# GpSimd subtracts the row maximum head by head with tensor-scalar instructions

**Trace summary.** How to read it: one execution, slowest core, us unless ns; L and a number is a source line. 1 busy time by engine, 2 the same in 40 slices (tenths; PEclk the granted TensorE clock), 3 DMA queues, 4 the chain that set the end, 5 groups by cost and what they waited for, 6 DMA issues and landing times.

```text
span 52.4 us, 1155 instructions; the slowest of 8 cores (51.0 to 52.4 us)
## 1 busy us (share of the span) xinstructions
PE 46.7 (89%) x381; PEld 35.9 (68%) x381; DVE 38.1 (73%) x178; ACT 28.9 (55%) x68; POOL 23.8 (45%) x38
## 2 busy tenths in 40 slices
PE   3994999999999999999999949999997999988910
PEld 1330659977787668877778738897766989967900
DVE  1898732339998899999899964156999699887020
ACT  4600265407695693894789847249448829065200
POOL 4970402304957093589998289900034400190000
DMA  0698899994000000000000000000000000001001
GB/s 0 119 138 195 222 308 268 316 318 176 4 6 0 0 13 0 0 0 0 0 0 13 0 0 0 0 0 6 0 0 0 0 0 0 13 0 31 25 0 50
DMA packets 1158, 2.91 MB, mean 56 GB/s; under 512 B 128, under 2 KB 512, under 8 KB 1152
## 3 DMA queue, kind: packets, MB, share of 16 engines
q1 hardware_dynamic: 1152, 2.84, 20.1%
HBM read 2.70 MB, written 0.13 MB: 54 GB/s over the span
## 4 chain that ended last, share of the span: by engine, by line
PE 64%; DVE 15%; DMA 8%; ACT 5%; issue 3%; SPq 1%; DVEq 0%
PE ps_t L441 12%; DMA front_sb<-front 8%; PE ps_o L458 7%; PE ps_s L425 7%; PE ps_chain L552 7%; DVE sco L885 3%; DVE sco L878 3%; ACT L732 2%; PE ps_w L361 2%; PE ps_o L537 2%; PE ps_chain L389 2%; PE ps_chain L386 2%; PE ps_s L402 2%; PE ps_w L537 2%; PE ps_w L425 2%
## 5 line engine op out<-in xcount | busy, mean ns | idle before, releaser
L298 POOL TENSOR_TENSOR sco<-sco,mx 128x512 f32<-128x512 f32 (+1 forms) x11 | 10.2, 933 | 6.6 <-DVE mx L878 6.6
L701 ACT ACTIVATE prob<-ps_t 128x512 f32<-128x512 f32 (+1 forms) x18 | 9.5, 549 | 3.2 <-PE ps_t L441 3.0
L441 PE MATMUL ps_t<-ident,sco 128*128 128x128 f32 x64 | 9.8, 281 | 0.1
L878 DVE CUSTOM_DVE_ANT_0 sco<-ps_s,mid_sb 128x256 f32<-128x256 f32 x22 | 8.2, 418 | 1.2 <-PE ps_w L425 0.8
L441 PEld LDWEIGHTS ps_t<-ident,sco 128*128 128x128 f32 x64 | 6.9, 141 | 1.6 <-issue 0.8
L316 POOL TENSOR_TENSOR gate_up_low<-gate_up_t,gate_up_high 128x512 fp32r<-128x512 f32 (+1 forms) x5 | 5.8, 1175 | 1.3 <-ACT gate_up_high L720 1.3
L357 PE MATMUL ps_s<-zeros 128*128 128x512 bf16 x10 | 4.9, 632 | 0.9 <-POOL zeros L276 0.9
L885 DVE TENSOR_SCALAR sco<-sco,mx 128x256 f32<-128x256 f32 x9 | 5.2, 610 | 0.0
L458 PE MATMUL ps_o<-prob,v_ext 128*32 128x128 f32 x128 | 5.1, 276 | 0.0
L324 POOL TENSOR_TENSOR hid_w<-hid,e_w 128x256 f32<-128x256 f32 x4 | 2.6, 670 | 5.1 <-DVE hid L1007 5.1
L552 PE MATMUL ps_chain<-down_t,hid_t 128*128 128x128 f32 x36 | 4.9, 275 | 0.0
(11 more groups left out here) (142 smaller groups left out, 103.0 us busy)
## 6 DMA issues: line engine op xcount, KB each, us to landing
gate_up_t<-w_gate_up SPq DMA_DIRECT2D x1, 768.0 KB, 9.7
down_t<-w_down SPq DMA_DIRECT2D x1, 576.0 KB, 10.7
mid_sb<-middle SPq DMA_DIRECT2D x1, 528.0 KB, 7.2
gate_up_t<-w_gate_up SPq DMA_DIRECT2D x1, 384.0 KB, 8.4
front_sb<-front SPq DMA_DIRECT2D x1, 257.0 KB, 4.0
x_in<-x SPq DMA_DIRECT2D x1, 128.0 KB, 2.5
out<-y_sb SPq DMA_DIRECT2D x2, 64.0 KB, 1.9
```

The source lines that it names most:

```text
L298: nc.gpsimd.tensor_tensor(sco[:, u, at], sco[:, u, at], mx[:, u, at].unsqueeze(2).to_broadcast([P, len(heads), S]), ALU.subtract).then_inc ...
L441: last = nc.tensor.transpose(ps_t[u % 2][:, at:at + P], sco[:, u, n, k * P:(k + 1) * P], ident[:])
L701: last = nc.scalar.activation(prob[:, u, at].rearrange("p n k s -> p (n k s)"), ps_t[u % 2][:, at.start * S:at.stop * S], ACT.Exp, scale=sign)
L878: nc.vector.tensor_tensor_reduce(out=sco[:, u, n, :], in0=score_banks[u % 3][:, n * S:(n + 1) * S], in1=mask_sb[:, t, :], scale=1.0, scala ...
```

**Old kernel.**

- time, median of 3 runs: 54.06 us
- profiled execution, span of its slowest core (core 5): 52.4 us
- spans of its 8 cores: 51.0 to 52.4 us
- TensorE (PE) busy: 46.7 us, 89% of the span
- VectorE (DVE) busy: 38.1 us, 73%
- ScalarE (ACT) busy: 28.9 us, 55%
- GpSimd (POOL) busy: 23.8 us, 45%
- granted TensorE clock, all cores: 1.000

**Computes.**

```python
qh = _split(q @ w_q.T + b_q)          # 16 heads of 8 features
kh = _split(k @ w_k.T + b_k)
vh = _split(v @ w_v.T + b_v)
scores = jnp.einsum('bhtd,bhsd->bhts', qh, kh) * scale + mask
attn = jax.nn.softmax(scores, axis=-1)
out = jnp.einsum('bhts,bhsd->bhtd', attn, vh)
...
return out @ w_o.T + b_o
```

**Patch.** GpSimd's function `shift` does one tensor-scalar instruction for each head of a unit that it has, with the head's maximum as a per-partition scalar. Before, it did one tensor-tensor instruction for all its heads of the unit, with the maxima broadcast along the keys. Each instruction now waits for the maximum of its own head; the semaphore is raised by the last one, as before once for each unit.

```diff
             def shift(u):
-                heads = shifted_heads("P", u)
-                at = slice(heads[0], heads[-1] + 1)
-                pool.wait_ge(maxed, maxed_before(u, heads[-1]))
-                nc.gpsimd.tensor_tensor(sco[:, u, at], sco[:, u, at], mx[:, u, at].unsqueeze(2).to_broadcast([P, len(heads), S]),
-                                        ALU.subtract).then_inc(shifted["P"], 1)
+
+                for n in shifted_heads("P", u):
+                    pool.wait_ge(maxed, maxed_before(u, n))
+                    last = nc.gpsimd.tensor_scalar(sco[:, u, n, :], sco[:, u, n, :], mx[:, u, n:n + 1], None, ALU.subtract)
+                last.then_inc(shifted["P"], 1)
```

**Effect.** Slower: a run takes 6.8% more time than it did.

With the change the kernel takes 58.79 us (median of 5 executions, 57.29 to 58.84 us); the kernel before, over 5 executions, took 56.70 us (53.78 to 57.77 us). The ratio is 1.068, with a 95% interval of 1.048 to 1.088: slower. The ratio compares only executions that lie within 1.5% of the fastest of their kernel and in which neither die was over 1% slower than the other (53.78 and 54.06 us before, 57.29 and 58.07 us after, in which two and four cores still had a lower clock), which is why it is larger than that of the two medians.

A forecast was written before the change was run, and what follows sets the result against it. The prediction took TensorE, then VectorE from 25.9 to 31.0 us, to bound the attention stretch, with GpSimd delaying VectorE. It summed 54.06 - 0.35 = 53.7 us, 8 times in 10 between 52.8 and 54.9 us.

The forecast's parts named there:

- TensorE sets the pace, GpSimd's subtraction is off the path: Attention stretch: waits stay on TensorE up to 25.9 us, then VectorE until 31.0 us; no transpose waits for GpSimd.
- A head takes 0.45 us: GpSimd's 128x256 tensor-scalar subtraction, with one large operand, estimated at 0.45 us; a pair then takes about 0.9 us.
- VectorE's stall of 0.9 us at 26.27 us: VectorE's subtraction, 1.25 us instead of 0.34 us behind GpSimd's instruction in flight; stall should shrink to about 0.4 us.
- TensorE's wait of 0.76 us: TensorE's idle time until VectorE's instruction ends, falling to about 0.3 us; 0.35 us gained after FFN waits take some.
- The strongest way to the other side: GpSimd pairs take 1.3 to 1.5 us, three end about 1 us later, transposes wait: 54.9 us; over 2% slower: 0.2.

The follow-up runs named there:

- the late units alone: Tensor-scalar form in units 10, 11, 13 and 15 only, against the kernel before, whose instruction units 0 to 9 keep; 55.73 to 57.63 us.

**Why the time rose, and where the prediction failed.**

The kernel went from 54.06 us to 58.79 us (56.70 us before, over five executions; ratio 1.068 with 1.048 to 1.088), against a forecast of 53.7 us. The main cause is the length of GpSimd's tensor-scalar instruction: 942 ns for a head of 128x256, where the tensor-tensor form took 645 ns. A pair of heads went from 1.04 to 1.88 us, GpSimd had no idle time from 20.4 to 32.3 us, and three transposes of TensorE waited 1.9 us for it in all. On cores at full clock that costs 2.0 us (from GpSimd's first subtraction to the end 42.0 us, before 39.9 us). With one tensor-tensor instruction per head in place of the tensor-scalar one such a core took 39.9 us again; with a second tensor-tensor instruction ahead of each, whose result nothing reads and which brought a head to 0.93 us, they took 42.4 us and more. Most of the rest is TensorE's clock: over two sets of executions of the changed kernel 39 of 72 cores had a stretch at half clock, before 22 of 168, and an execution ends with its slowest core. A core with a mean clock of 0.91 or less spanned 54.9 to 55.1 us before and 55.4 to 57.7 us with the change. Part of that is shown to come from the longer instruction too: in unit 0 alone it raised the share of such cores from 5 of 56 to 14 of 32. Some 0.2 to 0.3 us more lie outside the span: the metric exceeded the slowest core's span by 1.7 to 1.9 us before and by 2.0 to 2.2 us in the five executions that gave 58.79 us; nothing here explains it.

Point by point:

- **TensorE sets the pace, GpSimd's subtraction is off the path.** Right for the kernel before, whose transposes never waited for GpSimd. It could not be carried over to the changed kernel: GpSimd finished the pairs of units 10 and 11 only some 0.3 to 0.45 us before their transposes, and that of unit 15 some 0.95 us; the change takes 0.84 us more for each pair.
- **A head takes 0.45 us, between a memset of 311 ns and the tensor-tensor form of 645 ns.** This is the step that failed: it took 942 ns. The upper bound was an assumption, that one large operand is never dearer than two. Timed at the end of GpSimd's program, 256 columns took 0.91 us, with 2.4 ns a column against 1.6 ns, and only 0.09 us of it went with taking the scalar from SBUF instead of the instruction.
- **VectorE's stall of 0.9 us at 26.27 us, behind the GpSimd instruction in flight, shrinks with shorter instructions.** It shrank further than said, 0.34 us instead of 1.25 us, and not for the reason given. The instruction in flight before had only 0.1 us left; VectorE sat through the next one, of 1.03 us. After the change GpSimd's instructions there were 0.91 and 1.01 us long, hardly shorter, and still did not hold VectorE up; beside tensor-scalar instructions alone no subtraction of that core took more than 0.56 us. The Trainium skill, SBUF — State Buffer, section "Who interferes with whom", has a VectorE instruction in a two-port mode, which a tensor-scalar one can enter, fully blocked for the whole of the GpSimd instruction that was issued first. The 1.25 us of before agree with a full block, though there the GpSimd instruction began 0.07 us after VectorE's; so do the 1.77 us of two subtractions behind GpSimd's 1.32 us instruction for the FFN's weights, measured where GpSimd had one tensor-tensor instruction per head; 0.56 us for a subtraction that began and ended inside a 0.96 us tensor-scalar instruction of GpSimd do not.
- **That shortens TensorE's wait of 0.76 us and brings 0.35 us.** This failed as a step of its own. With one tensor-tensor instruction per head, where GpSimd stayed fast, the first stall shrank to 0.47 us, but VectorE's next two subtractions took 1.77 us behind GpSimd's instruction for the weights, and TensorE waited 0.8 us all the same. In the changed kernel the wait did vanish, but under longer ones for GpSimd.
- **The strongest way to the other side: 645 ns or more a head, which gives 54.9 us.** The waits of the transposes for GpSimd are what occurred; VectorE was not blocked as long. The size was short twice: the head took 942 ns rather than 645 ns, which puts the three pairs 2.6 us later (5.64 less 3.02), not 1 us, and the clock was not in it at all.
- **The clock.** The forecast took it as constant. With the tensor-scalar form in unit 0 alone, which only makes TensorE's first transpose 0.3 us later, 14 of 32 cores had a stretch at half clock (before, on the same chip, 5 of 56), and its four executions took 57.01 to 58.37 us although its cores at full clock spanned only 51.3 to 52.9 us. Without unit 0 the change still had 21 of 40 such cores, and with the late units alone 6 of 32, no more than before (10 of 56 on that chip). So the early gap is one cause; what the others are stays open.

**What to carry to other kernels.**

An instruction form that no row of the trace has is not bounded by other forms on the same engine: time it in a scratch position before moving work to it, at two sizes. When an engine off the critical path becomes slower, subtract its new time from the slack of each consumer one by one; GpSimd's idle time as a whole (45% busy) said nothing about three transposes with 0.3, 0.45 and 0.95 us of slack. And on eight cores a short gap in TensorE's work can cost more than its length, so the count of cores at lower clock belongs beside the time.

**What the hardware showed unasked.**

- GpSimd's tensor-scalar subtraction costs 0.58, 0.91 and 1.53 us at 128, 256 and 512 columns of float32, its tensor-tensor one 0.36, 0.57 and 0.98 us, from start to start; a copy of 256 columns takes 0.39 us.
- VectorE's 128x256 subtraction, 0.34 us alone, took 1.37 us when it began just behind the start of a GpSimd tensor-tensor instruction of 1.32 us, but 0.56 us inside a tensor-scalar one of 0.96 us.
- A gap of 0.4 us in TensorE's work at 11.7 us, where there was one of 0.07 us, went with a stretch at half clock on 14 of 32 cores, against 5 of 56; of the two in the trace one fell at 14.8 us and the other at 7.4 us, ahead of the gap. A fall cost 3.9 us on a core of the kernel before (54.9 less 51.0 us) and 2.4 us on one of the changed kernel (55.4 less 53.0 us), since TensorE, being slower, no longer waits three times for GpSimd: on two cores with the clock near 0.907 one wait, of 0.2 and of 0.6 us, is left of three. The Trainium skill, TensorE: Matmul & The Clock Gate, Part 1, ties the clock to how busy TensorE has been. The early gap agrees in direction; the late waits alone, with 6 of 32 cores against 10 of 56, do not show it, and cores also fell at 14 to 16 us in kernels without the early gap, so the gaps are not all of it.
